# A decoder layer on one core: the feed-forward's bias as two rows of a matmul instead of an addition on VectorE

## The chip, the cores and the metric

The kernel runs on one core of a Trainium2 chip. The metric is the device time of one execution in microseconds (us); of the kernel before there are three runs, 2366.34, 2367.63 and 2368.31 us, with a median of 2367.63 us.

## The reference

Sixty-four sequences `x` of 256 tokens with 256 dimensions go through one decoder layer in float32: causal self-attention with 16 heads and a linear position bias, cross-attention to 120 context tokens, and a feed-forward. Each of the three is added to its input, and each starts with a layer norm.

```python
x = x + attn(layernorm(x))
x = x + xattn(layernorm(x), ctx)
x = x + ffn(layernorm(x))

def ffn(x, weight, aux_weight1, aux_weight2, bias):
    h = x @ weight
    h = h @ aux_weight1
    h = h @ aux_weight2
    return tanh(h + bias)
```

The last block is what the change touches. It has no activation between its three matrices, so the kernel multiplies them into one 256x256 matrix `w_ffn` before the loop. The bias has 256 numbers, one for each output dimension.

## The kernel before

**Tiles and precision.** A sequence is a tile of 128 partitions by 2 blocks by 256. Operands of the matmuls with weights are split into a high part in the matmul's own format (`fp32r`) and the rest, so that such a product is three matmuls: high by high, high by low, low by high. The feed-forward (`tokens_out("FFN", "ffn", ...)`, L545 to L557) is thus 12 matmuls for a sequence: for each of two token blocks `m`, two blocks `k` of the contraction by three parts. They write one PSUM bank of 128x512.

**Order.** The program of each engine is written out by hand: `ORDER` (L65) lists, for TensorE (PE), ScalarE (ACT), VectorE (DVE), GpSimd (POOL) and the DMA queue of SyncE (SP), the items of one step. A step `t` works on several sequences at once: `("FFN", -2, 0)` is the feed-forward of sequence `t-2`, `("MAX", 1, 0)` the first score maximum of sequence `t+1`. Each engine takes its items strictly in this order and waits on semaphores of the others. `walk` (L304) runs the steps from -2 to 65; steps 6 to 61 are a loop of two steps a turn.

**Around the feed-forward, on each engine.** PE: `ATTEND 2`, `FFN`, `XMAX_T`, `MAX 0`, `MAX 1`, `ATTEND 3`, `MAX 2`, `MAX 3`, `MAX 4`, `HEADS_OUT 0`, `MAX 5`, `HEADS_OUT 1`, `XSCORE 0`. DVE: the low part of `XK` (every second step), `FFN` (the bias), `MAX 0` to `MAX 3`, `HEADS_OUT 0` and `1`, `MAX 4`. ACT: `XMAX_T`, `FFN` (tanh), `ATTEND 3`, `XSCORE 0`. POOL: `FFN` (the residual), then the layer norms.

**The feed-forward's path.** PE writes the bank, DVE adds the bias from a copy of it on all 128 partitions and writes `chain_n` in SBUF (L1037), ACT applies tanh in place (L854), POOL adds `chain_n` to the residual `res` (L1137), SP stores. The bank is given back when DVE has read it (`GIVEN_BACK`, L276).

**PSUM banks.** They are rings: three for `MAX` and `XMAX`, two for scores, one for attention outputs (`ATTEND`), two for everything else (`misc`, with `FFN`, `XMAX_T`, `HEADS_OUT`). PE waits at an item until the reader of the bank's last item has signalled (`take_bank`, L284). So `MAX 4` on PE waits for DVE to have reduced `MAX 1`, since both use the same one of three banks.

**Items that the prediction names.** `MAX u` (L581): bf16 scores of some heads, 4 matmuls of 128 columns or 2 of 256; DVE reduces each to row maxima (L962). `XMAX_T` (L614): the transpose of the cross-attention's maxima, copied out by ACT (L846). `ATTEND g` (L641) and `XATTEND g` (L661): float32 products with 32 output partitions each, four of them side by side in the four 32-partition strips of one bank; ACT copies two of them out at once (L821), and `HEADS_OUT` (L675) transposes that copy. `XSCORE` (L631): scores of the cross-attention.

Of the kernel before, what the change touches and what calls it, by code (L numbers as in the profile page):

```python
# [28 lines left out]
F32 = mybir.dt.float32  # L29
F32R = mybir.dt.float32r  # L30
# [76 lines left out]
        ("XMAX", -1, 7), ("XK", 0, 0), ("FFN", -2, 0), ("MAX", 1, 0), ("MAX", 1, 1), ("MAX", 1, 2),  # L107
# [61 lines left out]
def build(nc, x, ctx, wts, bias, alibi, out):  # L169
    turns = bank_turns()  # L170
    with ExitStack() as stack:
# [33 lines left out]
        bo = {n: sb(f"bias_{n}", [P, D]) for n in ("o", "xo", "ffn")}  # L205
# [7 lines left out]
        rsum = sb("rsum", [P, 2, H])  # L213
        half = sb("half", [P, NB])
# [37 lines left out]
        def wait_pair(eng, name, per, i, pairs):  # L252
# [23 lines left out]
            "FFN": ("ffn_taken", 1), "XV": ("xv_taken", 1),  # L276
# [78 lines left out]
        def _(sp):  # L355
# [8 lines left out]
            for n in bo:  # L364
                sp.dma_start(bo[n][:, :], bias[n].rearrange("(a d) -> a d", a=1).broadcast_to([P, D])).then_inc(sem("b_loaded"), 16)
            for n in ("v", "xv"):
                sp.dma_start(bcol[n][:, :], bias[n].rearrange("(a p) -> p a", p=P),
                             allow_slow_non_contiguous=True).then_inc(sem("b_loaded"), 16)
# [100 lines left out]
        def _(pe):  # L469
# [75 lines left out]
            def tokens_out(kind, w, src_t, ready):  # L545

                def f(i, b, _):
                    wait(pe, ready, 1, i, b, 1)
                    bk = blocks(take_bank(pe, kind, i, b))
                    for m in range(NB):  # L550
                        for k in range(NB):
                            for n, (h, wt) in enumerate(((0, w_hi), (0, w_lo), (1, w_hi))):
                                mm = pe.matmul(bk[:, m, :], src_t(h, k)[:, m * P:(m + 1) * P],  # L553
                                               wt[w][:, k, :], start=(k == 0 and n == 0),
                                               stop=(k == NB - 1 and n == 2))
                    mm.then_inc(sem(f"{kind}_pe"), 1)
                return f  # L557
# [179 lines left out]
        def _(act):  # L737
# [31 lines left out]
            def other_weights():  # L769

                for n, nm in enumerate(REST):
                    take_weight(len(FIRST) + n, nm, banks["misc"][(n + 1) % 2])
                act.wait_ge(sem("ctx_zeroed"), 1)
                act.wait_ge(sem("v_ones"), 2)

            def hi(kind, free):
# [3 lines left out]
                def f(i, b, _):  # L780
# [5 lines left out]
                    if isinstance(i, int) and kind in ("K", "Q") and b == 0:  # L786
                        act.wait_ge(sem("alibi_copied"), 1)
                        act.wait_ge(sem("b_loaded"), 16 * 9)
# [65 lines left out]
            def tanh(i, b, _):  # L854
                wait(act, "ffn_taken", 1, i, b, 1)
                act.activation(chain_n[:, :, :], chain_n[:, :, :], ACT.Tanh).then_inc(sem("tanh_done"), 1)  # L856
# [27 lines left out]
        def _(dve):  # L884
            dve.memset(half[:, :], -0.5).then_inc(sem("half_made"), 1)
            dve.memset(k_stack[0][:, :, :].bitcast(F32), 0.0).then_inc(sem("zeroed_dve"), 1)
# [30 lines left out]
            def scale_biases():  # L917

                dve.wait_ge(sem("b_loaded"), 16 * 9)
# [4 lines left out]
            def other_weights():  # L924

                for n, nm in enumerate(REST):
                    weight_rest(len(FIRST) + n, nm, banks["misc"][(n + 1) % 2])

# [108 lines left out]
            def ffn_bias(i, b, _):  # L1037
                wait(dve, "FFN_pe", 1, i, b, 1)
                bk = blocks(bank_of("FFN", i, b))
                dve.tensor_tensor(chain_n[:, :, :], bk,  # L1040
                                  bo["ffn"][:, :].unsqueeze(1).to_broadcast([P, NB, D]), ALU.add)\
                    .then_inc(sem("ffn_taken"), 1)

            def cross_free(i, b):
# [16 lines left out]
                "OUT_PROJ": residual1, "XOUT_PROJ": residual2, "FFN": ffn_bias,  # L1061
# [5 lines left out]
        def _(pool):  # L1067
# [35 lines left out]
            def normalise(kind, src, dst, free, bias_name, biased):  # L1103
# [3 lines left out]
                def f(i, b, _):  # L1107
# [20 lines left out]
                    if bias_name:  # L1128
                        wait(pool, f"{kind}_done", 1, i, b, 1)
                        if isinstance(i, int) and b == 0:  # L1130
                            pool.wait_ge(sem("b_loaded"), 16 * 9)
# [62 lines left out]
```

## Time and profile before

| | |
|---|---|
| time, median of three runs | 2367.63 us (2366.34 to 2368.31) |
| span of the profiled execution, first to last instruction | 2364.1 us |
| PE busy | 2213.3 us, 94% |
| DVE busy | 1708.1 us, 72% |
| ACT busy | 1416.2 us, 60% |
| POOL busy | 718.4 us, 30% |

The page gives the profiled execution's span and no separate device time for it; the median of the runs is 3.5 us above that span. A span counts from the first instruction to the last. Busy time of PE overlaps itself, since matmuls are pipelined: how fast they follow each other is read from the starts in the timeline, not from the durations. A matmul's shape is given as rows of contraction by columns of its weights ("128*32"), and what moves through as partitions by columns ("128x256").

### The profile page before, as it was taken

How to read it: one execution, taken by the hardware profiler on the slowest of the kernel's cores; microseconds unless marked ns; L12 is line 12 of the kernel's file. 1: busy time of each engine (PE TensorE's matmuls, PEld its weight loads, DVE VectorE, ACT ScalarE, POOL GpSimd, SP SyncE). 2: the span in 40 equal slices, each digit the busy share in tenths (PEclk: the TensorE clock that was granted, in tenths of full speed). 3: DMA queues.
4: the chain of work that ended last, by engine and by line, in shares of the span. 5: the costliest groups of instructions: out<-in, count | busy, mean ns of one | idle time of the engine just before them, and what ended most of it. 6: DMA issues, size and time to landing. Idle time of an engine off the chain costs nothing.

```text
span 2364.1 us, 67040 instructions
## 1 busy us (share of the span) xinstructions
PE 2213.3 (94%) x22072; PEld 1844.7 (78%) x22072; DVE 1708.1 (72%) x3710; ACT 1416.2 (60%) x3066; POOL 718.4 (30%) x1372
## 2 busy tenths in 40 slices
PE   4799999999999999999999999999999999999985
PEld 3678878887887888887887888788788788788774
DVE  4477778777777777777877877777777777777762
ACT  2466666666666666666666666666666666666651
POOL 3132332333333233233233233333323323323321
PEclk9899999999999999999999999999999999999995
DMA  6534433433443443443443443343344344344320
GB/s 129 130 89 109 113 100 101 116 101 104 107 110 98 110 114 92 114 111 89 106 120 96 107 107 101 99 118 105 102 109 107 94 110 119 87 114 111 96 76 23
DMA packets 165322, 244.83 MB, mean 104 GB/s; under 512 B 20128, under 2 KB 88464, under 8 KB 162200
## 3 DMA queue, kind: packets, MB, share of 16 engines
q1 hardware_dynamic: 163612, 244.21, 39.4%
q8 instruction: 28, 0.46, 0.1%
q10 hardware_dynamic: 1664, 0.01, 0.0%
q14 instruction: 18, 0.15, 0.0%
HBM read 53.13 MB, written 33.56 MB: 37 GB/s over the span
## 4 chain that ended last, share of the span: by engine, by line
PE 71%; DVE 11%; POOL 7%; issue 5%; ACT 2%; SPq 2%; DMA 1%; POOLq 1%; DVEq 0%; ACTq 0%
PE ps_misc L539 14%; PE ps_misc L553 12%; PE ps_score L628 6%; PE ps_max L610 5%; PE ps_attend L652 4%; PE ps_misc L523 4%; PE ps_misc L682 4%; PE ps_score L627 4%; PE ps_score L637 4%; DVE neg_max_s L973 4%; POOL chain_n L1125 3%; PE ps_max L598 3%; PE ps_misc L697 3%; DVE st_LN L991 2%; PE ps_misc L564 2%
## 5 line engine op out<-in xcount | busy, mean ns | idle before, releaser
L811 ACT ACTIVATE probs<-ps_score 128x384 f32<-128x384 f32 x1024 | 476.3, 495 | 148.8 <-PE ps_score L628 147.8
L973 DVE TENSOR_REDUCE neg_max_s<-ps_max 128x2 f32<-128x512 f32 (+1 forms) x768 | 478.9, 678 | 5.2 <-PE ps_max L592 4.0
L818 ACT ACTIVATE xprobs<-ps_score 120x512 f32<-120x512 f32 x512 | 292.5, 597 | 250.9 <-PE ps_score L637 212.8
L1111 POOL TENSOR_SCALAR ve_LN<-mv_LN 128x2 f32<-128x2 f32 x192 | 37.0, 193 | 1105.5 <-DVE mv_LN L995 1083.2
L981 DVE TENSOR_REDUCE neg_max_x<-ps_max 128x4 f32<-128x480 f32 x512 | 316.5, 650 | 21.8 <-PE ps_max L610 10.0
L628 PE MATMUL ps_score<-q_stack,k_stack 128*128 128x256 f32 x1024 | 316.6, 335 | 0.0
L627 PE MATMUL ps_score<-q_stack,k_stack 128*128 128x128 f32 x1024 | 287.3, 281 | 6.5 <-DMA q_stack<-neg_max_t_s 3.3
L627 PEld LDWEIGHTS ps_score<-q_stack,k_stack 128*128 128x128 f32 x1024 | 195.2, 191 | 40.8 <-issue 18.6
L1139 POOL TENSOR_TENSOR res<-res,chain_n 128x512 f32<-128x512 f32 x64 | 81.5, 1274 | 410.5 <-ACT chain_n L856 410.5
L637 PE MATMUL ps_score<-xq_stack,xk_stack 128*120 128x256 f32 x1024 | 201.9, 309 | 3.9 <-DMA xq_stack<-neg_max_t_x 2.9
L598 PE MATMUL ps_max<-k_stack,q_stack 127*128 127x256 bf16 x1024 | 194.9, 281 | 4.4 <-DVE neg_max_s L973 0.8
L628 PEld LDWEIGHTS ps_score<-q_stack,k_stack 128*128 128x128 f32 x1024 | 196.3, 192 | 0.0
L610 PE MATMUL ps_max<-xk_stack,xq_stack 127*128 127x120 bf16 x2048 | 184.0, 219 | 3.8 <-DMA xq_stack<-q_nat 2.7
L637 PEld LDWEIGHTS ps_score<-xq_stack,xk_stack 128*120 128x120 f32 x1024 | 139.1, 184 | 59.9 <-ACT xprobs L818 27.7
L682 PE MATMUL ps_misc<-ident,heads_t 128*128 128x128 f32 x1024 | 159.3, 279 | 27.5 <-DVE chain_t L947 25.7
L947 DVE TENSOR_TENSOR chain_t<-ps_misc,chain_t 128x512 fp32r<-128x512 f32 x128 | 88.1, 688 | 119.1 <-ACT chain_t L796 116.3
L828 ACT ACTIVATE heads_t<-ps_attend 128x512 f32<-128x512 f32 x256 | 152.7, 597 | 26.1 <-PE ps_attend L671 17.6
L652 PE MATMUL ps_attend<-probs,v_aug 128*32 128x256 f32 x2048 | 164.4, 393 | 0.0
L956 DVE SCALAR_TENSOR_TENSOR q_nat<-ps_misc,bias_xq,q_nat 128x256 fp32r<-128x256 f32 x128 | 56.0, 479 | 136.2 <-ACT q_nat L804 136.2
L671 PE MATMUL ps_attend<-xprobs,xv_aug 120*32 120x256 f32 x2048 | 152.1, 392 | 2.2 <-ACT heads_t L828 1.4
L682 PEld LDWEIGHTS ps_misc<-ident,heads_t 128*128 128x128 f32 x1024 | 116.8, 142 | 46.2 <-DVE chain_t L947 38.4
L1125 POOL TENSOR_SCALAR chain_n<-res,rstd_LN,nmr_LN 128x256 f32<-128x256 f32 x256 | 140.9, 559 | 27.1 <-POOL nmr_LN L1120 27.1
(147 smaller groups left out, 5391.0 us busy)
## 6 DMA issues: line engine op xcount, KB each, us to landing
k_stack<-k_nat SPq DMA_DIRECT2D x192, 256.0 KB, 3.8
q_stack<-q_nat SPq DMA_DIRECT2D x192, 256.0 KB, 3.7
xq_stack<-q_nat SPq DMA_DIRECT2D x192, 256.0 KB, 3.7
xk_stack<-scr_xk SPq DMA_DIRECT2D x192, 128.0 KB, 2.6
x_in<-in_x SPq DMA_DIRECT2D x64, 256.0 KB, 2.7
scr_xk<-k_nat SPq DMA_DIRECT2D x32, 512.0 KB, 3.0
out_y<-res SPq DMA_DIRECT2D x64, 256.0 KB, 2.2
ctx_in<-in_ctx SPq DMA_DIRECT2D x32, 240.0 KB, 3.0
```

Of the source, the lines that this page charges most:

```text
L539: mm = pe.matmul(bk[:, m, :], wt[w][:, k, m * P:(m + 1) * P], src_t(h, k), start=(k == 0 and n == 0), stop=(k == NB - 1 and n == 2))
L553: mm = pe.matmul(bk[:, m, :], src_t(h, k)[:, m * P:(m + 1) * P], wt[w][:, k, :], start=(k == 0 and n == 0), stop=(k == NB - 1 and n == 2))
L598: mm = pe.matmul(two[:, j, :], narrow(qs[0:SHIFT, h, P:T]), narrow(ks[0:SHIFT, h, :]), start=True, stop=True)
L610: mm = pe.matmul(bk[:, j * C:(j + 1) * C], narrow(xq_stack[0:SHIFT, h, qb * P:(qb + 1) * P]), narrow(xk_stack[0:SHIFT, b % 2, h, 0:C]), st ...
L627: pe.matmul(bk[:, P:T], ks[:, h, P:T], qs[:, h, P:T], start=True, stop=True)
L628: pe.matmul(bk[:, T:2 * T], ks[:, h, 0:P], qs[:, h, :], start=True, stop=True)\
L637: mm = pe.matmul(bk[0:C, j * T:(j + 1) * T], xk_stack[:, b % 2, h, 0:C], xq_stack[:, h, :], start=True, stop=True)
L682: mm = pe.transpose(bk[:, g * P:(g + 1) * P], heads_t[:, g, qb * P:(qb + 1) * P], ident[:, :])
L811: act.activation(probs[:, h % 8, :], bank_of("SCORE", i, b, h)[:, P:4 * P], ACT.Exp)\
L818: act.activation(xprobs[0:C, at:at + 2, :], blocks(bank_of("XSCORE", i, b, u))[0:C], ACT.Exp).then_inc(sem("xprobs_ready"), 1)
L973: dve.tensor_reduce(o, ins, AX.X, ALU.max, negate=True).then_inc(sem("max_taken"), 1)
L981: dve.tensor_reduce(neg_max["x"][:, 4 * g:4 * g + 4, qb], bk, AX.X, ALU.max, negate=True).then_inc(sem("xmax_taken"), 1)
```

## The change

The bias is added by PE. Two rows of SBUF, on partitions 64 and 65, hold the high part of the bias and the rest; a matmul with two rows of ones as its weights adds both to every token's sum. It follows the six matmuls of each token block, so a feed-forward has 14 matmuls instead of 12. Tanh reads the PSUM bank itself and gives it back; DVE's item `FFN` is gone. Before the loop ACT makes the high part, DVE the rest and the combined rows in three small instructions, and the DMA of the bias goes to 2 partitions instead of 128.

```diff
     "DVE": (
...
-        ("XMAX", -1, 7), ("XK", 0, 0), ("FFN", -2, 0), ("MAX", 1, 0), ("MAX", 1, 1), ("MAX", 1, 2),
+        ("XMAX", -1, 7), ("XK", 0, 0), ("MAX", 1, 0), ("MAX", 1, 1), ("MAX", 1, 2),
...
+        ffn_rows = sb("ffn_rows", [66, D], F32R)
+        ffn_ones = sb("ffn_ones", [66, P], F32R)[64:66, :]
+        ffn_bias = sb("ffn_bias", [66, D])[64:66, :]
...
-            "FFN": ("ffn_taken", 1), "XV": ("xv_taken", 1),
+            "FFN": ("tanh_done", 1), "XV": ("xv_taken", 1),
...
+            sp.dma_start(ffn_bias, bias["ffn"].rearrange("(a d) -> a d", a=1).broadcast_to([2, D]))\
+                .then_inc(sem("ffn_loaded"), 16)
...
+                    if kind == "FFN" and isinstance(i, int) and b == 0:
+                        pe.wait_ge(sem("ffn_rows_made"), 3)
+                        pe.wait_ge(sem("ffn_ones_made"), 1)
...
-                                               stop=(k == NB - 1 and n == 2))
+                                               stop=(k == NB - 1 and n == 2 and kind != "FFN"))
+                        if kind == "FFN":
+                            mm = pe.matmul(bk[:, m, :], ffn_ones, ffn_rows[64:66, :], start=False, stop=True)
...
+                act.wait_ge(sem("ffn_loaded"), 16)
+                act.activation(ffn_rows[64:66, :], ffn_bias, ACT.Copy).then_inc(sem("ffn_hi"), 1)
...
             def tanh(i, b, _):
-                wait(act, "ffn_taken", 1, i, b, 1)
-                act.activation(chain_n[:, :, :], chain_n[:, :, :], ACT.Tanh).then_inc(sem("tanh_done"), 1)
+                wait(act, "FFN_pe", 1, i, b, 1)
+                act.activation(chain_n[:, :, :], blocks(bank_of("FFN", i, b)), ACT.Tanh)\
+                    .then_inc(sem("tanh_done"), 1)
...
             dve.memset(half[:, :], -0.5).then_inc(sem("half_made"), 1)
+            dve.memset(ffn_ones.bitcast(F32), 1.0).then_inc(sem("ffn_ones_made"), 1)
...
                     weight_rest(len(FIRST) + n, nm, banks["misc"][(n + 1) % 2])
+                dve.wait_ge(sem("ffn_hi"), 1)
+                dve.wait_ge(sem("consts"), 1)
+                rows = ffn_rows[64:66, :]
+                dve.tensor_tensor(ffn_bias, ffn_bias, rows.bitcast(F32), ALU.subtract)\
+                    .then_inc(sem("ffn_rows_made"), 1)
+                dve.wait_ge(sem("ffn_rows_made"), 1)
+                dve.tensor_scalar(ffn_bias, ffn_bias, ident[64:66, 65:66], None, ALU.mult)\
+                    .then_inc(sem("ffn_rows_made"), 1)
+                dve.wait_ge(sem("ffn_rows_made"), 2)
+                dve.scalar_tensor_tensor(out=rows, in0=rows.bitcast(F32), scalar=ident[64:66, 64:65], in1=ffn_bias,
+                                         op0=ALU.mult, op1=ALU.add).then_inc(sem("ffn_rows_made"), 1)
...
-            def ffn_bias(i, b, _):
-                wait(dve, "FFN_pe", 1, i, b, 1)
-                bk = blocks(bank_of("FFN", i, b))
-                dve.tensor_tensor(chain_n[:, :, :], bk,
-                                  bo["ffn"][:, :].unsqueeze(1).to_broadcast([P, NB, D]), ALU.add)\
-                    .then_inc(sem("ffn_taken"), 1)
```

## Rows read from the trace of the kernel before

**Rows 1.** The page: PE's busy time, and the chain that ended last by engine.
```profile
PE 2213.3 (94%) x22072; PEld 1844.7 (78%) x22072; DVE 1708.1 (72%) x3710; ACT 1416.2 (60%) x3066; POOL 718.4 (30%) x1372
...
PE 71%; DVE 11%; POOL 7%; issue 5%; ACT 2%; SPq 2%; DMA 1%; POOLq 1%; DVEq 0%; ACTq 0%
```

**Rows 2.** Waits of PE's weight loads, 200 to 2200 us: total us, times, longest.
```profile
PEld ps_max L598 <- DVE neg_max_s L973: 13.3, 57, 0.2
```

**Rows 3.** The chain in order of time, 1028 to 1034 us: start, us, what.
```profile
1028.95 1.63 PE ps_misc L553 x12
...
1031.23 1.27 DVE neg_max_s L973 x2
...
1032.55 0.40 PE ps_max L598 x2
```

**Rows 4.** Timeline of PE, 1030.2 to 1032.8 us: start, us, instructions.
```profile
1030.29 0.28 PE L553 MATMUL ps_misc<-w_ffn_hi,chain_t 128*128 128x256 f32 x1
1030.41 0.27 PE L618 MATMUL ps_misc<-ident,neg_max_x 128*32 128x128 f32 x1
1030.52 0.39 PE L592 MATMUL ps_max<-k_stack,q_stack 127*128 127x128 bf16 x4
1030.75 0.39 PE L598 MATMUL ps_max<-k_stack,q_stack 127*128 127x256 bf16 x2
1031.07 0.42 PE L652 MATMUL ps_attend<-probs,v_aug 128*32 128x256 f32 x4
1031.31 0.40 PE L652 MATMUL ps_attend<-probs,v_aug 128*32 128x256 f32 x4
1031.52 0.40 PE L656 MATMUL ps_attend<-probs,v_aug 128*32 128x128 f32 x8
...
1032.10 0.39 PE L592 MATMUL ps_max<-k_stack,q_stack 127*128 127x128 bf16 x4
1032.55 0.40 PE L598 MATMUL ps_max<-k_stack,q_stack 127*128 127x256 bf16 x2
1032.79 0.28 PE L682 MATMUL ps_misc<-ident,heads_t 128*128 128x128 f32 x1
```

**Rows 5.** Timeline of DVE in the same step; in brackets the idle time before.
```profile
1030.61 0.69 DVE L1040 TENSOR_TENSOR chain_n<-ps_misc,bias_ffn 128x512 f32<-128x512 f32 x1 [0.70 <-PE ps_misc L553]
1031.21 2.47 DVE L973 TENSOR_REDUCE neg_max_s<-ps_max 128x4 f32<-128x512 f32 x4
```

**Rows 6.** Timeline of ACT in the same step.
```profile
1030.71 0.27 ACT L850 ACTIVATE neg_max_t_x<-ps_misc 32x128 fp32r<-32x128 f32 x1 [2.26 <-PE ps_misc L618]
1031.33 0.63 ACT L856 ACTIVATE chain_n<-chain_n 128x512 f32<-128x512 f32 x1 [0.35 <-DVE chain_n L1040]
1031.99 0.60 ACT L828 ACTIVATE heads_t<-ps_attend 128x512 f32<-128x512 f32 x1
```

**Rows 7.** Timeline of PE where strips of 32 columns end (ATTEND 2, XATTEND 0).
```profile
1028.88 0.38 PE L553 MATMUL ps_misc<-w_ffn_hi,chain_t 128*128 128x256 f32 x1
1029.11 0.28 PE L553 MATMUL ps_misc<-w_ffn_lo,chain_t 128*128 128x256 f32 x1
...
1036.12 0.40 PE L671 MATMUL ps_attend<-xprobs,xv_aug 120*32 120x256 f32 x4
1036.45 0.38 PE L637 MATMUL ps_score<-xq_stack,xk_stack 128*120 128x256 f32 x1
```

**Rows 8.** Weight loads of two lines: ns min/median/max, first and last start.
```profile
L618 PEld LDWEIGHTS ps_misc<-ident,neg_max_x x64: 94/94/102, 117.9 to 2324.8; 128*32 128x32 f32 x64
...
L553 PEld LDWEIGHTS ps_misc<-w_ffn_hi,chain_t x512: 186/188/330, 153.3 to 2358.1; 128*128 128x128 f32 x171
```

**Rows 9.** DVE before the loop (timeline), and an operation of 256 elements a partition.
```profile
49.82 7.26 DVE L973 TENSOR_REDUCE neg_max_s<-ps_max 128x4 f32<-128x512 f32 x12 [0.56 <-PE ps_max L592]
...
L1016 DVE TENSOR_TENSOR chain_n<-ps_misc,rsum x256: 423/424/426, 87.6 to 2341.8; 128x256 f32<-128x256 f32 x128
```

**Rows 10.** Timeline of the kernel's end.
```profile
2358.12 0.41 PE L553 MATMUL ps_misc<-w_ffn_lo,chain_t 128*128 128x256 f32 x1
...
2358.33 0.41 PE L553 MATMUL ps_misc<-w_ffn_hi,chain_t 128*128 128x256 f32 x1
2358.79 0.69 DVE L1040 TENSOR_TENSOR chain_n<-ps_misc,bias_ffn 128x512 f32<-128x512 f32 x1 [3.02 <-PE ps_misc L553]
```

More of the change, by code:

```diff
@@ L204, in build @@
         ctx_in = sb("ctx_in", [C, 2, D])
-        bo = {n: sb(f"bias_{n}", [P, D]) for n in ("o", "xo", "ffn")}
+        bo = {n: sb(f"bias_{n}", [P, D]) for n in ("o", "xo")}
+        ffn_rows = sb("ffn_rows", [66, D], F32R)
         bcol = {n: sb(f"bias_{n}", [P, NB]) for n in ("q", "k", "v", "xq", "xk", "xv")}
@@ L787, in f @@
                         act.wait_ge(sem("alibi_copied"), 1)
-                        act.wait_ge(sem("b_loaded"), 16 * 9)
+                        act.wait_ge(sem("b_loaded"), 16 * 8)
                         act.wait_ge(sem("b_scaled"), 1)
@@ L917, in scale_biases @@
             def scale_biases():
-                dve.wait_ge(sem("b_loaded"), 16 * 9)
+                dve.wait_ge(sem("b_loaded"), 16 * 8)
                 dve.tensor_scalar(bcol["q"][:, :], bcol["q"][:, :], SCALE["q"], None, ALU.mult)
@@ L1060, in _ @@
                                          cross_free),
-                "OUT_PROJ": residual1, "XOUT_PROJ": residual2, "FFN": ffn_bias,
+                "OUT_PROJ": residual1, "XOUT_PROJ": residual2,
             })
@@ L1130, in f @@
                         if isinstance(i, int) and b == 0:
-                            pool.wait_ge(sem("b_loaded"), 16 * 9)
+                            pool.wait_ge(sem("b_loaded"), 16 * 8)
                         pool.tensor_tensor(src[b % 2][:, :, :], src[b % 2][:, :, :],
```

## The prediction, made before the changed kernel was run

> **What bounds the kernel now.** I read the page first, then the waits, then one step of the chain in order of time, then the timeline of that step engine by engine. The page shows PE busy for 94% of the span and 71% of the chain that ended last on it [rows 1]: what takes PE time is paid, unless PE waits just behind it. DVE has 72% of busy time and 11% of the chain. So an instruction taken off DVE is worth nothing by itself; it counts only where PE waits for DVE. The waits of PE's weight loads name one such place close to the change: `MAX` matmuls (L598) wait for DVE's maxima (L973) 13.3 us in 57 steps, 0.23 us a step [rows 2]. The chain in order of time shows which one it is: it leaves PE at the end of the feed-forward, passes to DVE, runs through two reductions there, and comes back to PE at 1032.55 [rows 3]. That is `MAX 4`, which needs the bank of `MAX 1`.
>
> The timeline says how large this wait is. `MAX 3` starts at 1032.10; four matmuls of that shape take 0.23 us from start to start (1030.52 to 1030.75), so PE is free at 1032.33 and waits 0.22 us until 1032.55 [rows 4]. DVE is late because the bias occupies it from 1030.61, and the first reduction starts at 1031.21 [rows 5]. The inputs of that reduction were there before: the last matmul of `MAX 0` starts 0.06 before 1030.75 and lasts about 0.22 us, so about 1030.95 [rows 4].
>
> **The change part by part.**
>
> *Taken off DVE:* 0.69 us a step [rows 5], of which 1030.95 to 1031.21, 0.26 us, stands between PE and `MAX 4`. Whether it becomes a gain depends on when PE itself gets there.
>
> *Added to PE:* two matmuls of 256 columns a feed-forward. In the stream of L553 and L618 such a matmul takes 0.12 us from start to start (1030.29 to 1030.41) [rows 4], so at least 0.24 us a step if they join the stream like any other. But they contract over 2 rows on partitions 64 and 65; all their neighbours use the array's full height. No matmul before has so few rows. The nearest thing in the trace is the other dimension: `ATTEND` and `XATTEND` use strips of 32 columns, and around them the stream breaks.
>
> - Going in: the pair of L598 in front of `ATTEND 3` takes 0.32 us to the next start (1030.75 to 1031.07), the same pair in front of a full-height L682 takes 0.24 (1032.55 to 1032.79) [rows 4]: 0.08 us.
> - Coming out: the last four of `XATTEND 0` start at 1036.12 and the next full matmul at 1036.45, 0.33 us [rows 7], where one such four follows another in 0.21 (1031.31 to 1031.52) [rows 4] or 0.24: about 0.10 us.
> - The first full matmul behind it: 0.23 us to the next (1028.88 to 1029.11) [rows 7] instead of 0.12, since its own weights were not loaded ahead: 0.11 us.
>
> The transpose L618, which also has 32 columns, joins without any break (0.11 us to the next, [rows 4]), so it isn't a small shape as such that costs, but working in strips. I take the two-row matmul as a strip of rows, and price it as going in and out of strips: own time 0.12, going in 0.08, its own 128 columns of weights not loaded ahead 0.11, coming out 0.10, weights of the next matmul 0.11, together 0.52 us for the first token block. Behind the second comes L618, whose load of 32 columns is 94 ns against 188 [rows 8], half: 0.46 us. Sum 0.98, and I take 0.95 us, as the steps were read at 0.01 and some overlap. The ends: nothing, if they run beside their neighbours as the four strips do; 0.24 us if they join the stream; 1.1 us if every term is a tenth larger.
>
> The Trainium skill, page "TensorEngine Tiling (Array Packing)", section Key Properties, says that changing the tiling mode, not only the tile, drains the engine. The breaks at `ATTEND` agree with that for strips of columns; for strips of rows no run here shows it. By this rule the sum is the one with breaks; without it, the one of 0.24 us.
>
> *What PE's 0.95 us does to the step.* PE would reach `MAX 4` at 1032.33 + 0.95 = 1033.28, 0.73 us later than before. DVE: `MAX 0` is ready at 1030.95 + 0.95 = 1031.90, the reduction starts 0.69 us later than before, so it hides just below PE's own delay. ACT: `ATTEND 3` ends at 1031.92 (1031.52 + 0.40, [rows 4]) + 0.95 = 1032.87, ACT's copy of it takes 0.60 [rows 6], so `HEADS_OUT` can start at about 1033.53, where it started at 1032.79 [rows 4]: 0.74 us. So of 0.95 us, 0.22 is absorbed in the old wait, and 0.73 to 0.74 us a step are lost. Behind `HEADS_OUT` PE runs on into `XSCORE` and the projection, from whose end the chain goes on to the next layer norm, so nothing there takes it back.
>
> *Tanh.* It reads PSUM instead of SBUF: 0.63 us [rows 6], and a copy of the same shape out of PSUM takes 0.60 in the same rows, so no change in length. It stands behind the copy of `XMAX_T` in ACT's order, which ends 0.57 us after 1030.41, and can start at about 1031.0 + 0.95, and ends near 1032.6, before ACT needs `ATTEND 3` at 1032.87. The bank is now held until then; its next user is `HEADS_OUT 0`, which waits for a later ACT item anyway. Nothing for either. If tanh were 0.3 us longer, it would delay the copy of `ATTEND 3` by a few hundredths at most. POOL's residual starts later by less than the step shifts; DVE's `HEADS_OUT`, which waits for it, shifts with the step: nothing.
>
> *Before the loop.* DVE gets three dependent instructions on 2 partitions and 256 elements, 0.42 us each by the nearest row [rows 9], with some 0.15 us between them: 1.6 us. DVE stood idle 0.56 us there, and then comes a run of twelve maxima that paces PE [rows 9]: +1.1 us, once. The DMA of the bias replaces another at the same place of SP's queue: nothing, or half a us gained. The ones on DVE at the start: under 0.1 us.
>
> *At the end.* The last feed-forward is followed by DVE's 0.69 us [rows 10], which goes: -0.7 us. The matmuls there follow each other in 0.21 us (2358.12 to 2358.33), so two of them with breaks cost 1 to 1.5 us: +0.5 us.
>
> *The sum.* A feed-forward is followed by `MAX` of a further sequence in steps 2 to 62, 61 of them: 61 x 0.74 = 45 us, and with 1.1 and 0.5, 46 to 47 us. Against the profiled span that is 2364.1 + 46 = 2410; the median of the runs is 3.5 us above that span, and the predicted time is 2367.6 + 46, rounded to **2413 us**.
>
> **The rivals.**
>
> *The rows join the stream without a break.* For it: 127, 120 and 128 rows mix freely in the trace, and L618 with 32 columns joins too. Against: none of these is a strip. Then PE is at `MAX 4` at 1032.33 + 0.24 = 1032.57, 0.02 later than before; `MAX 0` is ready at 1031.19 instead of the old start of 1031.21, so DVE is no help and no harm; ACT's copy ends near 1032.78 and `HEADS_OUT` starts near 1032.82 to 1032.85, 0.03 to 0.06 later. The bias would have moved into a wait. 61 x 0.02 to 0.06, and 1 us before the loop: 2369 to 2373 us.
>
> *A part of the break.* The strip is entered and left, but weights are loaded ahead: 2 x (0.12 + 0.08 + 0.10) = 0.6 us, less 0.22: 0.38 us a step, 2392 us; with only one of the two breaks 0.2 us, 2380.
>
> *Faster.* The rows run beside their neighbours, as four strips of `ATTEND` share one 0.21 us [rows 4]. Then PE is at `MAX 4` at 1032.33, and DVE has `MAX 1` reduced 0.26 us earlier, by 1032.29: the old wait of 0.22 us vanishes, 61 x 0.22 = 13 us: 2355 us. It decides as soon as both matmuls cost less than about 0.15 us of PE together. Against it: neighbours use all rows and the same bank, and nothing in full height overlaps in these rows.
>
> **How the numbers follow.** Full break 0.58 (own range 2393 to 2422, with a price a step between 0.42 and 0.88), part of it 0.12 (2377 to 2393), no break 0.20 (2366 to 2373), faster 0.10 (2352 to 2362). What a measurement can tell from no change is 0.2%, 4.7 us. No break divides into 0.14 within that and 0.06 slower. So slower 0.76, same 0.14, faster 0.10. The range from 2367 to 2421 leaves out the faster case and the edges, under 2 in 10.
>
> **What would show it.** In the changed timeline: how long the start of the two-row matmul stands behind the one before it (0.2 against 0.12), and the one after it behind that (0.3 against 0.12); if both are 0.12, the forecast's price is wrong. PE's wait of L598 for L973 should be gone from the waits or moved to `HEADS_OUT` waiting for ACT's copy. The loop's two steps should be 1.5 us longer together. DVE should start `MAX 0` straight from PE. The prediction is wrong if the two-row matmuls keep the pace of the stream.

## The result, and the profile after

The changed kernel takes 2421.16 us (median of 4 runs, 2420.31 to 2422.34), the kernel before beside it 2367.19 us (4 runs, 2366.34 to 2368.31). The ratio is 1.0226, with a 95% interval of 1.0213 to 1.0239: slower by 54 us, where 45 us were forecast (2413 us); the time lies at the upper edge of the forecast's range, 2421 us. The profiled execution took 2421.79 us with a span of 2420.0 us, 55.9 us more than the span before.

The page of the changed kernel, PE's busy time and the chain that ended last by engine [rows 1]:

```profile
PE 2276.8 (94%) x22200; PEld 1874.0 (77%) x22200; DVE 1676.5 (69%) x3650; ACT 1405.3 (58%) x3067; POOL 716.3 (30%) x1372
...
PE 78%; DVE 7%; POOL 7%; issue 4%; ACT 2%; SPq 1%; DMA 1%; POOLq 0%; DVEq 0%; ACTq 0%
```

PE has 128 instructions more, two for each of 64 feed-forwards, and 64 us more of busy time; DVE has 32 us less. PE's share of the chain rose from 71% to 78%, DVE's fell from 11% to 7%. The work that left DVE counted only where PE waited for it; what came to PE is on the path in nearly every step.

The timeline of the same step as in [rows 4 to 7], now 23 us later (start, us, engine, instructions; PEld is the load of weights):

```profile
1050.91 0.38 PE L561 MATMUL ps_misc<-w_ffn_hi,chain_t 128*128 128x256 f32 x1
...
1051.37 0.19 PEld L561 LDWEIGHTS ps_misc<-w_ffn_lo,chain_t 128*128 128x128 f32 x1
1051.48 0.28 PE L561 MATMUL ps_misc<-w_ffn_lo,chain_t 128*128 128x256 f32 x1
...
1051.60 0.28 PE L561 MATMUL ps_misc<-w_ffn_hi,chain_t 128*128 128x256 f32 x1
1051.81 0.18 PEld L565 LDWEIGHTS ps_misc<-ffn_rows,ffn_ones 2*128 2x128 f32 x1
1051.81 0.38 PE L565 MATMUL ps_misc<-ffn_rows,ffn_ones 2*128 2x256 f32 x1
1052.12 0.19 PEld L561 LDWEIGHTS ps_misc<-w_ffn_hi,chain_t 128*128 128x128 f32 x1
1052.12 0.39 PE L561 MATMUL ps_misc<-w_ffn_hi,chain_t 128*128 128x256 f32 x1
...
1052.34 0.28 PE L561 MATMUL ps_misc<-w_ffn_lo,chain_t 128*128 128x256 f32 x1
...
1052.82 0.28 PE L561 MATMUL ps_misc<-w_ffn_hi,chain_t 128*128 128x256 f32 x1
...
1053.03 0.38 PE L565 MATMUL ps_misc<-ffn_rows,ffn_ones 2*128 2x256 f32 x1
...
1053.34 0.28 PE L628 MATMUL ps_misc<-ident,neg_max_x 128*32 128x128 f32 x1
...
1053.46 0.40 PE L602 MATMUL ps_max<-k_stack,q_stack 127*128 127x128 bf16 x4
...
1053.83 0.57 ACT L868 ACTIVATE chain_n<-ps_misc 128x512 f32<-128x512 f32 x1
1053.89 2.63 DVE L998 TENSOR_REDUCE neg_max_s<-ps_max 128x4 f32<-128x512 f32 x4 [1.96 <-PE ps_max L602]
...
1054.47 0.40 PE L666 MATMUL ps_attend<-probs,v_aug 128*32 128x128 f32 x8
...
1054.93 0.60 ACT L840 ACTIVATE heads_t<-ps_attend 128x512 f32<-128x512 f32 x1 [0.53 <-PE ps_attend L666]
1055.04 0.39 PE L602 MATMUL ps_max<-k_stack,q_stack 127*128 127x128 bf16 x4
...
1055.27 0.39 PE L608 MATMUL ps_max<-k_stack,q_stack 127*128 127x256 bf16 x2
1055.58 0.42 PEld L692 LDWEIGHTS ps_misc<-ident,heads_t 128*128 128x128 f32 x4 [0.22 <-ACT heads_t L840]
1055.59 0.66 PE L692 MATMUL ps_misc<-ident,heads_t 128*128 128x128 f32 x4
...
1056.08 0.39 PE L608 MATMUL ps_max<-k_stack,q_stack 127*128 127x256 bf16 x2
```

The starts show the price. The two-row matmul L565 starts 0.21 us behind the one before it (1051.60 to 1051.81), the next one 0.31 behind that (1052.12), and the one after it 0.22 later (1052.34); between full-height matmuls further into the stream the pitch is 0.12. The weights are seen too: inside the stream they are loaded 0.11 us ahead of their matmul (1051.37 for 1051.48), at the two-row matmul and at the one behind it only when the matmul itself starts. The second one costs 0.21 in and 0.31 out, then L628 is followed at 0.12, as before. From its first matmul to `XMAX_T` the feed-forward takes 1053.34 - 1050.91 = 2.43 us, where it took 1030.41 - 1028.88 = 1.53 [rows 4, 7]: **+0.90**.

`MAX 4` (1055.27) follows `MAX 3` (1055.04) without a wait; the 0.22 us of before [rows 4] are gone. But `HEADS_OUT 0` (L692) now stands at a wait, for ACT's copy, which began at 1054.93. From `XMAX_T` to `HEADS_OUT 0` it is 2.25 us, before 2.38: **-0.13**, that is -0.22 and +0.09. From there to `MAX 5` it is 0.49, before 0.44 (1032.79 to 1033.23): **+0.05**, since after the wait the second transpose's weights are not loaded ahead. Together +0.82 us a step. The waits of PE's weight loads, 200 to 2200 us, show the exchange:

```profile
PEld ps_misc L692 <- DVE chain_t L972: 32.6, 56, 0.7
...
PEld ps_misc L692 <- ACT heads_t L840: 11.8, 55, 0.2
```

The line of [rows 2], 13.3 us in 57 waits for DVE, has no successor, and in its place stand 11.8 us in 55 waits for ACT. The next turn of the loop confirms the step: `XMAX_T` two steps on starts at 1125.09 instead of 1100.51, so two steps take 71.75 us instead of 70.10.

**Where the 55.9 us lie,** by the starts of `XMAX_T` in both traces: 61 steps +49.3; the first interval, before them, +1.0; the last interval +2.8; before the first `XMAX_T` +2.2; behind the last one +0.55.

### The profile page after: what moved, and what is told of

It is laid out like the page before. It is cut to its first block, busy times and chain, and to the rows that moved or that the text cites. A ratio compares the mean times of both kernels' runs of the same rounds, so it can differ in the third digit from the quotient of the medians.

```text
span 2420.0 us, 67239 instructions
## 1 busy us (share of the span) xinstructions
PE 2276.8 (94%) x22200; PEld 1874.0 (77%) x22200; DVE 1676.5 (69%) x3650; ACT 1405.3 (58%) x3067; POOL 716.3 (30%) x1372
## 4 chain that ended last, share of the span: by engine, by line
PE 78%; DVE 7%; POOL 7%; issue 4%; ACT 2%; SPq 1%; DMA 1%; POOLq 0%; DVEq 0%; ACTq 0%
PE ps_misc L544 14%; PE ps_misc L561 13%; PE ps_score L638 6%; PE ps_attend L662 6%; PE ps_max L620 5%; PE ps_misc L692 5%; PE ps_misc L528 4%; PE ps_max L608 4%; PE ps_score L637 4%; PE ps_score L647 4%; POOL chain_n L1143 3%; PE ps_misc L707 3%; PE ps_max L602 3%; PE ps_attend L666 2%; DVE st_LN L1016 2%
## 5 line engine op out<-in xcount | busy, mean ns | idle before, releaser
L998 DVE TENSOR_REDUCE neg_max_s<-ps_max 128x2 f32<-128x512 f32 (+1 forms) x768 | 485.0, 680 | 131.5 <-PE ps_max L602 126.7
L692 PE MATMUL ps_misc<-ident,heads_t 128*128 128x128 f32 x1024 | 163.1, 283 | 26.2 <-DVE chain_t L972 24.8
L692 PEld LDWEIGHTS ps_misc<-ident,heads_t 128*128 128x128 f32 x1024 | 116.1, 142 | 54.6 <-DVE chain_t L972 37.4
```

Source lines behind the costliest of these rows:

```text
L692: mm = pe.transpose(bk[:, g * P:(g + 1) * P], heads_t[:, g, qb * P:(qb + 1) * P], ident[:, :])
L998: dve.tensor_reduce(o, ins, AX.X, ALU.max, negate=True).then_inc(sem("max_taken"), 1)
```

## The experiments

The theory: a matmul with fewer rows than its neighbours breaks the stream on both sides, and this alone makes the loss; DVE's relief is worth little. Its rivals: the place on partitions 64 and 65, the two more matmuls as such, the number of them, or a loss elsewhere than on PE. All runs together, each ratio to runs of the kernel before made beside it (medians 2365.77 to 2368.93 us). "A step" is the median difference to the kernel before of the intervals between starts of `XMAX_T`, in one profiled execution of each kernel; within a trace, eight in ten of these differences lie within 0.04 us of the median:

| | time, us | ratio to before, 95% | a step, us |
|---|---|---|---|
| changed | 2421.16 | 1.0213 to 1.0239 | +0.82 |
| full_height | 2376.06 | 1.0025 to 1.0053 | +0.145 |
| rows_at_0 | 2421.37 | 1.0208 to 1.0242 | +0.83 |
| half_height | 2420.84 | 1.0209 to 1.0243 | +0.83 |
| no_addition | 2358.26 | 0.9946 to 0.9975 | -0.09 |
| rows_and_addition | 2421.73 | 1.0211 to 1.0245 | +0.83 |
| one_wide | 2388.12 | 1.0073 to 1.0107 | +0.35 |
| one_wide_full | 2377.59 | 1.0028 to 1.0062 | +0.16 |
| changed_split | 2417.83 | 1.0196 to 1.0230 | +0.81 |
| changed_split_self | 2415.34 | 1.0190 to 1.0218 | +0.75 |
| folded | 2362.74 | 0.9963 to 0.9983 | -0.09 |
| folded_split | 2363.72 | 0.9967 to 0.9985 | -0.11 |
| folded_split_self | 2357.36 | 0.9951 to 0.9978 | -0.17 |

### The height of the bias matmul

**full_height**: the changed kernel with 128 rows of ones, and zeros in the other 126 rows of the bias.

```diff
-        ffn_rows = sb("ffn_rows", [66, D], F32R)
+        ffn_rows = sb("ffn_rows", [P, D], F32R)
...
-        ffn_ones = sb("ffn_ones", [66, P], F32R)[64:66, :]
+        ffn_ones = sb("ffn_ones", [P, P], F32R)[:, :]
...
+            dve.memset(ffn_rows[:, :].bitcast(F32), 0.0).then_inc(sem("ffn_ones_made"), 1)
...
-                            mm = pe.matmul(bk[:, m, :], ffn_ones, ffn_rows[64:66, :], start=False, stop=True)
+                            mm = pe.matmul(bk[:, m, :], ffn_ones, ffn_rows[:, :], start=False, stop=True)
```

> The changed kernel with the bias matmul in the array's full height: 128 rows of ones as weights, and a tile of 128 rows that is zero but for the two rows of the bias. Number, columns and place of the matmuls are the same. Theory (strips of rows): the price is in going in and out of a strip, so each such matmul costs 0.12 us from start to start, like its neighbours, the feed-forward grows by 0.24 us instead of 0.90, most of it goes into PE's old wait for the maxima, and a step is 0.02 to 0.06 us longer than before: 62 steps give 1 to 4 us, and with some 3 us before and behind the loop the time is 2369 to 2375 us. Rival (more work): two more matmuls that add to the same bank cost 0.9 us whatever their height: 2421 us. Rival (tanh from PSUM, or the bank held until tanh): the loss has nothing to do with the matmuls' shape: 2421 us.

Measured 2376.06 us (2375.78 to 2378.32), 45 us less than the changed kernel by the height alone. PE's timeline of the same step:

```profile
1035.14 0.28 PE L561 MATMUL ps_misc<-w_ffn_hi,chain_t 128*128 128x256 f32 x1
1035.26 0.28 PE L565 MATMUL ps_misc<-ffn_rows,ffn_ones 128*128 128x256 f32 x1
1035.38 0.28 PE L561 MATMUL ps_misc<-w_ffn_hi,chain_t 128*128 128x256 f32 x1
...
1036.09 0.28 PE L565 MATMUL ps_misc<-ffn_rows,ffn_ones 128*128 128x256 f32 x1
1036.21 0.27 PE L628 MATMUL ps_misc<-ident,neg_max_x 128*32 128x128 f32 x1
...
1038.44 0.66 PE L692 MATMUL ps_misc<-ident,heads_t 128*128 128x128 f32 x4
1038.94 0.39 PE L608 MATMUL ps_max<-k_stack,q_stack 127*128 127x256 bf16 x2
```

The bias matmul is now one of the stream, 0.12 in and 0.12 out. A part of the expectation missed: the time lies just above its range and the step is +0.145. `HEADS_OUT 0` starts 2.23 us behind `XMAX_T` instead of 2.38, and `MAX 5` 0.50 behind that instead of 0.44: +0.24 - 0.15 + 0.06 = +0.15. The wait for ACT (11.7 us in 56 waits, 200 to 2200 us) takes back part of what the vanished wait for DVE gives, and the expectation had not counted it. Since this kernel keeps the two matmuls, tanh from PSUM and the longer hold of the bank, none of the three makes these 45 us.

**rows_at_0** and **half_height**: the two rows on partitions 0 and 1; and 64 rows on partitions 64 to 127, 62 of them zeros.

```diff
# rows_at_0
-        ffn_rows = sb("ffn_rows", [66, D], F32R)
+        ffn_rows = sb("ffn_rows", [2, D], F32R)
...
-        ffn_ones = sb("ffn_ones", [66, P], F32R)[64:66, :]
+        ffn_ones = sb("ffn_ones", [2, P], F32R)[0:2, :]
...
# half_height
-        ffn_rows = sb("ffn_rows", [66, D], F32R)
+        ffn_rows = sb("ffn_rows", [P, D], F32R)
...
-        ffn_ones = sb("ffn_ones", [66, P], F32R)[64:66, :]
+        ffn_ones = sb("ffn_ones", [P, P], F32R)[64:128, :]
...
```

> The changed kernel with the two rows of ones and of the bias on partitions 0 and 1 instead of 64 and 65. Theory (strips of rows): it is the height that makes a strip, not its place: 0.21 us going in, 0.31 coming out, 2421 us within 3. Rival (the place): a strip that starts at partition 0 joins the stream like the 120 and 127 rows that start there: 2369 to 2375 us.

> The changed kernel with the bias matmul over 64 rows, partitions 64 to 127: 64 rows of ones, and zeros but for two rows of the bias. It tells whether a strip of half the array breaks the stream too. Theory (any height that works in strips is a strip): 0.21 us going in, 0.31 coming out as with two rows: 2419 to 2423 us. Rival (only heights of 32 rows or less break): 2374 to 2378 us, as in full height.

Measured 2421.37 us (2418.47 to 2422.77) and 2420.84 us (2419.60 to 2422.53): both like the changed kernel. PE's timeline of half_height:

```profile
1052.81 0.28 PE L561 MATMUL ps_misc<-w_ffn_hi,chain_t 128*128 128x256 f32 x1
1053.02 0.38 PE L565 MATMUL ps_misc<-ffn_rows,ffn_ones 64*128 64x256 f32 x1
1053.33 0.39 PE L561 MATMUL ps_misc<-w_ffn_hi,chain_t 128*128 128x256 f32 x1
1053.55 0.28 PE L561 MATMUL ps_misc<-w_ffn_lo,chain_t 128*128 128x256 f32 x1
```

0.21, 0.31 and 0.22, the same three numbers as with two rows. The place of the two rows does not count, and 64 rows cost what 2 do. Being less than the neighbours' height is not enough for a break: matmuls of 127 rows (L602, 0.12 behind L628 in the first timeline) and of 120 (the transposes of the context, four in 0.34 us from 989.67 in the trace of before) make none. Where between 64 and 120 rows the break begins, no run shows.

### What the addition on DVE was worth

**no_addition** is the kernel before without DVE's item; it leaves the bias out. **rows_and_addition** keeps DVE's addition and adds the two-row matmuls, with zeros in the rows.

```diff
# no_addition
-        ("XMAX", -1, 7), ("XK", 0, 0), ("FFN", -2, 0), ("MAX", 1, 0), ("MAX", 1, 1), ("MAX", 1, 2),
+        ("XMAX", -1, 7), ("XK", 0, 0), ("MAX", 1, 0), ("MAX", 1, 1), ("MAX", 1, 2),
...
-                act.activation(chain_n[:, :, :], chain_n[:, :, :], ACT.Tanh)
+                act.activation(chain_n[:, :, :], blocks(bank_of("FFN", i, b)), ACT.Tanh)
# rows_and_addition
+            dve.memset(ffn_rows[64:66, :].bitcast(F32), 0.0).then_inc(sem("ffn_ones_made"), 1)
...
+                        if kind == "FFN":
+                            mm = pe.matmul(bk[:, m, :], ffn_ones, ffn_rows[64:66, :], start=False, stop=True)
```

> The kernel before without VectorE's addition, tanh straight from PSUM, and no matmul in its place: the bias is left out of the result. It shows what taking the addition off VectorE is worth alone. Theory: PE's wait of 0.22 us a step for the maxima goes; HEADS_OUT then waits for ACT's copy of ATTEND 3, which comes only a little earlier, so 0.15 to 0.20 us a step remain: 62 steps give 9 to 12 us, and 0.7 at the end: 2354 to 2358 us. Rival (VectorE is not on the path): 2366 to 2368 us. Rival (the whole 0.69 us of the addition is on the path): 62 x 0.69 = 43 us: 2324 us.

> The kernel before, with VectorE's addition and tanh from SBUF as they were, and the two matmuls of two rows on partitions 64 and 65 added to the feed-forward, with zeros in the place of the bias. It shows what the matmuls cost alone. Theory: the feed-forward is 0.9 us longer; VectorE's addition starts when it ends, and the wait for the maxima stays but is shorter, since XMAX_T starts late behind the strip; HEADS_OUT comes about where it comes in the changed kernel, where ACT's copy holds it. So a step is 0.80 to 0.84 us longer than before, like the changed kernel: 2420 to 2427 us. Rival (the relief of VectorE is worth its 0.22 us in the changed kernel too): 62 x 0.22 = 13 us more than the changed kernel: 2432 to 2437 us.

Measured 2358.26 us (2357.60 to 2359.96) and 2421.73 us (2420.15 to 2422.43). With the two-row matmuls in, DVE's addition costs nothing that can be measured: +0.83 a step with it, +0.82 without. Alone, its removal gives 0.09 us a step, where 0.15 to 0.20 was expected. PE's weight loads of no_addition, waits from 200 to 2200 us, say why:

```profile
PEld ps_misc L682 <- ACT heads_t L828: 11.9, 57, 0.2
```

It is the same wait for ACT as in the changed kernel, in 57 steps. The 0.22 us that DVE cost were not all there to be won: with DVE out of the way ACT's copy holds `HEADS_OUT 0`, which starts 2.23 us behind `XMAX_T` instead of 2.38, 0.15 earlier, and `MAX 5` gives 0.06 of that back, as in full_height.

### One matmul instead of two

**one_wide** adds the bias of both token blocks by one two-row matmul of 512 columns ahead of the twelve; **one_wide_full** does the same at full height.

```diff
+                    if kind == "FFN":
+                        pe.matmul(bk, ffn_ones, ffn_rows[64:66, :].unsqueeze(1).to_broadcast([2, NB, D]),
+                                  start=True, stop=False, skip_group_check=True)
...
-                        if kind == "FFN":
-                            mm = pe.matmul(bk[:, m, :], ffn_ones, ffn_rows[64:66, :], start=False, stop=True)
...
```

> The changed kernel with one bias matmul a feed-forward instead of two: 512 columns, two rows on partitions 64 and 65, ahead of the twelve others, so right behind ATTEND 2. Theory (strips): the strip is entered once, and from another strip, whose end was paid before as well: going in and the end of ATTEND together are one break as before, then its own weights not loaded ahead 0.10, 512 columns 0.21, coming out 0.09, and the first feed-forward matmul's weights, which were not loaded ahead before either: 0.41 us in place of 0.90. Of that the old wait takes 0.22 and HEADS_OUT's wait for ACT gives 0.14 back: 0.33 us a step, 62 steps give 20 us, and some 3 us at both ends: 2389 to 2394 us. Rival (price by the column: 512 columns cost what two times 256 do): 2421 us.

> The same single matmul of 512 columns ahead of the others, in full height (128 rows of ones, zeros but for two rows of the bias). Theory (strips): no break, 0.21 us of columns as in the full-height pair, and the weights not loaded ahead behind ATTEND are those of this matmul instead of the next one's: like full_height, 2374 to 2377 us. Rival (behind ATTEND a wide first matmul costs more, or less, than a pair at the end): outside 2372 to 2380 us.

Measured 2388.12 us (2387.05 to 2389.31) and 2377.59 us (2376.62 to 2378.99): one_wide's step of 0.35 us is near the expected 0.33 and its time 0.9 us below its range, one_wide_full is 0.6 us above its range. PE's timeline of one_wide, then of one_wide_full:

```profile
1037.19 0.49 PE L559 MATMUL ps_misc<-ffn_rows,ffn_ones 2*128 2x512 f32 x1
1037.61 0.38 PE L564 MATMUL ps_misc<-w_ffn_hi,chain_t 128*128 128x256 f32 x1
```

```profile
1034.08 0.50 PE L559 MATMUL ps_misc<-ffn_rows,ffn_ones 128*128 128x512 f32 x1
1034.41 0.28 PE L564 MATMUL ps_misc<-w_ffn_hi,chain_t 128*128 128x256 f32 x1
```

The next matmul starts 0.42 us behind the two-row one and 0.33 behind the full one, so coming out costs 0.09; the late weights of the matmul after it cost 0.10 more (the step from it to the next is 0.22 in one_wide, 0.12 in one_wide_full). The feed-forward of one_wide takes 1039.14 - 1037.19 = 1.95 us to `XMAX_T`, +0.42 to before, less than half of the two narrow ones' +0.90, though as many columns go through the array. So the price belongs to the change of height and not to the columns. Going in is free here, behind the strips of `ATTEND 2`: the wide matmul starts 0.33 us behind the last group of `ATTEND 2` (0.34 in one_wide_full), as the first matmul of the feed-forward does in the trace of before (1028.55 to 1028.88).

### The wait behind it

If `HEADS_OUT 0` waits for ACT's copy of two pairs of heads, it should gain from a copy in two token halves, since it needs the first half alone. **changed_split** does so in the changed kernel, for self- and cross-attention.

```diff
+                    if g == 3:
+                        act.activation(heads_t[:, 2:4, 0:P], bk[:, :, 0:P], ACT.Copy).then_inc(sem(taken + "_half"), 1)
+                        act.activation(heads_t[:, 2:4, P:T], bk[:, :, P:T], ACT.Copy).then_inc(sem(taken), 1)
...
                     if qb == 0:
-                        wait(pe, taken, 2, i, b, 2)
+                        wait(pe, taken, 2, i, b, 1)
+                        wait(pe, taken + "_half", 1, i, b, 1)
+                    else:
+                        wait(pe, taken, 2, i, b, 2)
```

> The changed kernel with one edit on ACT: the copy of the second pair of attention outputs is made in two halves of 128 tokens, and HEADS_OUT 0 waits for the first half only. It tests the term that came out larger than forecast: 0.82 us a step measured against 0.74. Theory: HEADS_OUT waits for ACT's copy, about 0.09 us beyond the forecast's moment, and since it waits, the weights of its second matmul aren't loaded ahead, 0.05 us more. With half the copy to wait for both go: 0.14 us less a step, 62 steps give 9 us: 2411 to 2414 us. Rival (the missing 0.08 us is elsewhere, in the strips or in VectorE's maxima): 2420 to 2422 us.

Measured 2417.83 us (2416.36 to 2421.72), and only 0.01 us a step less than the changed kernel: missed. The trace shows the gain and its loss. The wait for ACT at `HEADS_OUT 0` is gone and PE runs 0.08 us ahead through the score, the projection and the layer norm; then this is given back at the second cross-attention transpose, `XHEADS_OUT 1`. The waits of PE and its weight loads there, 200 to 2200 us:

```profile
PEld ps_misc L695 <- issue: 36.0, 56, 0.7
...
PE ps_misc L695 <- DVE chain_t L980: 26.5, 56, 0.5
```

The changed kernel has 32.6 us at this place, and 21.6 for PE itself: 0.06 to 0.09 us a step more. The split had put a second wait ahead of `XHEADS_OUT 1` too. Either this was the cause, or DVE's work there was the next bound in any case. **changed_split_self** tells them apart: it splits the self-attention alone and leaves the cross-attention's copy and wait as they were (the cut below is against changed_split).

```diff
-                    if g == 3:
+                    if g == 3 and kind == "ATTEND":
...
+                    if kind == "XHEADS_OUT":
+                        if qb == 0:
+                            wait(pe, taken, 2, i, b, 2)
-                    if qb == 0:
+                    elif qb == 0:
                         wait(pe, taken, 2, i, b, 1)
                         wait(pe, taken + "_half", 1, i, b, 1)
```

> The changed kernel with ScalarE's copy of the second pair of self-attention heads in two token halves, and HEADS_OUT 0 waiting for the first half only; the cross-attention's copy and its wait stay as they are in the changed kernel. Theory (in changed_split the 0.08 us won at HEADS_OUT was given back by the second wait that the split also put ahead of XHEADS_OUT 1): the win stays, the step is 0.07 to 0.08 us shorter than in the changed kernel, about +0.74 us against before; 62 steps x 0.08 = 5 us, 2415 to 2418. Rival (VectorE's work at XHEADS_OUT was the next bound in any case): the step is +0.81 to 0.82 as in changed_split, 2419 to 2422.

Measured 2415.34 us (2412.76 to 2417.41), +0.75 us a step. The win stays. The same two views:

```profile
PEld ps_misc L698 <- DVE chain_t L983: 32.6, 56, 0.7
...
PE ps_misc L698 <- DVE chain_t L983: 21.6, 56, 0.5
```

Both are at the changed kernel's values again, and the wait for `heads_t` is absent. The two kernels differ in the cross-attention's copy too, but not in what it brings: `XHEADS_OUT 0` starts 14.74 us behind `XMAX_T` in both, and DVE's item ahead of `XHEADS_OUT 1` ends 16.26 us behind it in both. From there to `XHEADS_OUT 1` it is 0.15 us with the extra wait and 0.06 without (medians of 54 steps). So the wait for ACT cost 0.07 us a step, and the extra wait on PE's queue had cost as much as the split gave. The times alone don't tell the two apart, as the intervals of their ratios overlap; the step and these starts do.

### The bias without any instruction in the loop

**folded** puts the bias into the weights. The layer norm's rows have a mean of zero. If each column of `w_ffn` is shifted to sum to zero and then gets bias/256 in all its 256 rows, and the layer norm adds 1 to its output, the product is the old one plus the bias. The shift is made on the first of the three matrices, the 1 goes into a constant that POOL adds anyway. DVE's addition goes, and PE has no instruction more in the loop. Before the loop DVE makes the shift, and PE adds the bias to the product of the weights with two float32 matmuls of full height.

```diff
+                dve.tensor_reduce(f0_mean[:, :], f0_t, AX.X, ALU.add, negate=True).then_inc(s, 1)
...
+                for k in range(NB):
+                    dve.tensor_scalar(f0_t[:, k, :], f0_t[:, k, :], f0_mean[:, k:k + 1], None, ALU.add).then_inc(s, 1)
...
+                    if fold:
+                        mm = pe.matmul(bk[:, m, :], fold_k[:, :], bo["ffn"][:, :], start=False, stop=True)
...
-                    pool.tensor_scalar(nmr[:, :], mr[:, :], -1.0, 0.0, ALU.mult, ALU.add).then_inc(sem(s), 1)
+                    pool.tensor_scalar(nmr[:, :], mr[:, :], -1.0, 1.0 if kind == "LN3" else 0.0, ALU.mult, ALU.add).then_inc(sem(s), 1)
```

> The kernel before with the feed-forward's bias computed by no instruction in the loop. Layer norm's output has a mean of zero over the 256 dimensions, so a number that is the same in all rows of a column of the weights changes nothing; and if 1 is added to that output, a column is multiplied by 1 in all 256 rows. So each column of the combined weights gets its mean taken off and the bias divided by 256 put in before the loop, POOL adds 1 in an instruction that the layer norm has anyway, tanh reads PSUM, and VectorE's addition is gone. Theory (taking the addition off VectorE alone is worth what no_addition shows, 0.09 us a step, since HEADS_OUT waits for ACT): as no_addition, plus up to 1 us before the loop: 2356 to 2361 us. Rival (the offset costs something in the loop): 2366 us or more.

**folded_split** and **folded_split_self** add the two splits of above to it.

> The folded kernel with ACT's copy of the second pair of attention outputs in two halves and HEADS_OUT 0 waiting for the first half only. Theory: then PE's old wait of 0.22 us for the maxima is gone and no new one takes its place: 62 x 0.22 to 0.24 = 14 to 15 us less than before, 1 us at the ends: 2351 to 2355 us. Rival (the next wait is close behind: XSCORE for its DMA, or the transposes of the heads for VectorE): no better than folded, 2356 to 2361 us.

> The kernel with the bias folded into the weights, and the same split in the self-attention alone. Theory: the step is 0.16 to 0.18 us shorter than before (0.09 of folded and 0.07 to 0.08 of the split), 5 us less than folded, 2357 to 2360. Rival (bound at XHEADS_OUT in any case): step -0.10 as in folded_split, 2361 to 2364.

Measured 2362.74 us (9 runs, 2361.60 to 2366.09), 2363.72 us (11 runs, 2358.73 to 2365.43) and 2357.36 us (5 runs, 2356.21 to 2359.39). All three beat both kernels. folded has the expected step, -0.09, but its time lies 1.7 us above its range: its first `XMAX_T` comes 6.7 us later than before, where up to 1 us ahead of the loop was expected. folded_split missed its expectation for the reason of changed_split: `XHEADS_OUT 1` starts 0.15 us behind DVE there too, in the other two 0.06. folded_split_self came out as expected. PE's timeline of folded_split_self:

```profile
1027.32 0.27 PE L625 MATMUL ps_misc<-ident,neg_max_x 128*32 128x128 f32 x1
...
1029.47 0.60 PE L695 MATMUL ps_misc<-ident,heads_t 128*128 128x128 f32 x4
1029.96 0.40 PE L605 MATMUL ps_max<-k_stack,q_stack 127*128 127x256 bf16 x2
```

`XMAX_T` to `HEADS_OUT 0` is 2.15 us instead of 2.38: the whole 0.22 of the old wait is won. `MAX 5` follows 0.49 behind it instead of 0.44 and starts 0.06 behind the end of DVE's reduction of `MAX 2`, so it now stands at DVE, and 0.17 a step remains. The interval of the ratio, 0.9951 to 0.9978, overlaps with that of folded; what shows the split's worth is the step, -0.17 against -0.09.

## Why the prediction was right, and where its sum was not

The direction and the likeliest case, a full break on both sides, were right; the time came out 8 us above the forecast. By its steps:

- **The price of the two matmuls: right, 0.90 where 0.95 was taken.** Going in 0.09 (0.08 forecast), coming out with the late weights of its own 0.19 (0.21), the next matmul's weights 0.10 (0.11). At the second, L628 pays 0.01 for its weights where half of 0.11 was forecast. The reading of the strips of 32 columns in `ATTEND` [rows 4, 7] as a price for strips of rows was an analogy; full_height and half_height show it to hold: 0.12 at 128 rows, 0.21 in and 0.31 out at 64 and at 2. The Trainium skill, page "TensorEngine Tiling (Array Packing)", section Key Properties, says that changing the tiling mode drains the engine. These breaks agree with it for rows; the draining itself no row shows. The Trainium skill, page "TensorE: Matmul & The Clock Gate", section "Why this matters for your kernels", says that a single matmul of 32 rows takes as long as one of 128. No matmul here has 32 rows of contraction; between neighbours of full height, one of 2 rows takes 0.41 to 0.50 us of the stream in these traces, one of 128 rows 0.12.
- **The 0.22 us that the old wait absorbs: right.** `MAX 4` no longer waits, and DVE starts `MAX 0` straight from PE (the row of 1053.89).
- **What a step loses: mis-sized, 0.82 where 0.73 to 0.74 was forecast.** The forecast saw `HEADS_OUT 0` come to stand at ACT's copy, but put that at the same moment at which PE would arrive. It let the copy begin at the modelled end of `ATTEND 3`, 0.40 us behind the start of its last matmuls; the copy begins 0.46 behind it (1054.47 to 1054.93), as the rows of before had shown (1031.52 to 1031.99 in [rows 4, 6]). And it forgot that the transposes after a wait have no weights loaded ahead, 0.05. A price taken 0.05 too high hid part of both. changed_split_self shows the wait to be real.
- **The count: two of 64 feed-forwards were left out of the sum.** The 61 steps brought 49.3 us where 45 were forecast. The first interval has a feed-forward as well, +1.0. The last interval costs +2.8, and PE is at its lower clock there: in the rows of the changed kernel below the two-row matmul has 0.34 in and 0.51 out, and the next 0.38.

```profile
2376.04 0.58 PE L561 MATMUL ps_misc<-w_ffn_hi,chain_t 128*128 128x256 f32 x1 [0.61 <-DVE chain_t L972]
...
2377.27 0.41 PE L561 MATMUL ps_misc<-w_ffn_hi,chain_t 128*128 128x256 f32 x1
2377.61 0.58 PE L565 MATMUL ps_misc<-ffn_rows,ffn_ones 2*128 2x256 f32 x1
2378.12 0.58 PE L561 MATMUL ps_misc<-w_ffn_hi,chain_t 128*128 128x256 f32 x1
2378.50 0.41 PE L561 MATMUL ps_misc<-w_ffn_lo,chain_t 128*128 128x256 f32 x1
...
2380.21 0.40 PE L628 MATMUL ps_misc<-ident,neg_max_x 128*32 128x128 f32 x1
```

  That feed-forward takes 4.17 us to `XMAX_T`, before 2.73 (2322.17 to 2324.90): +1.44. The other 1.4 us of this interval go with PE at 1.2 GHz for longer, as a window of the changed kernel shows (us, PE busy, PEld, DVE, ACT, POOL, granted clock, DMA share, GB/s):

```profile
2370.00:2374.00 4.00, 3.28 (x27) 2.62 (x28) 2.89 (x7) 0.00 (x0) 2.37 (x6) 0.50 0.00 0
```

  For the same work, 2316 to 2320 us, the kernel before was granted 0.92. How much of this the change brings is open: the same interval costs +1.85 us in full_height, without a break, and -0.15 in no_addition.
- **Tanh: right, it costs nothing.** Out of PSUM it takes 0.57 us (0.63 before, [rows 6]), and ACT is idle for 0.53 before it needs `ATTEND 3` (the rows of 1053.83 and 1054.93).
- **The end: right**, +0.55 where +0.5 was forecast.
- **Before the loop: +2.2 us in the profile where +1.1 was forecast**, and its cause is not settled. DVE's three instructions are there:

```profile
48.94 0.42 DVE L945 TENSOR_TENSOR ffn_bias<-ffn_bias,ffn_rows 2x256 f32<-2x256 f32 x1
...
49.77 0.48 DVE L951 SCALAR_TENSOR_TENSOR ffn_rows<-ffn_rows,ident,ffn_bias 2x256 fp32r<-2x256 f32 x1
50.28 7.26 DVE L998 TENSOR_REDUCE neg_max_s<-ps_max 128x4 f32<-128x512 f32 x12
```

  They take 1.3 us, and the maxima start 0.46 later than in [rows 9]. Then PE's granted clock is 0.50 from 50 to 58 us, before it was 0.63 and 1.00. But no_addition, which changes nothing there, has its first `XMAX_T` 1.6 us later too, and the three folded kernels, with one beginning, have it 6.7, 4.7 and 2.0 us later. One profile doesn't tell this term.
- **The base.** The forecast added its sum to the median of before, 3.5 us above the profiled span. After, the median stands 1.2 us above it. By luck this hid 2.3 of the 10 us by which the sum fell short (46 forecast, 55.9 measured between the spans).

The rivals: no break (2369 to 2373) is what full_height does, at 2376, so its price for the joining was right but for the wait for ACT. A part of the break is excluded by the rows of 1051.81 and 1052.12, where the weights come late and both sides are paid. The faster case needed rows that run beside their neighbours; no row of any trace shows that.

## What to carry to other kernels

A matmul with 64 rows or 2 between matmuls of full height costs the stream 0.4 to 0.5 us here, at a granted clock of 1.00 (2.4 GHz), where a full one costs 0.12: fill it with zeros to full height, put it where a break is paid already, or fold it into an operand that is multiplied anyway. A wait that ends on one engine is worth only the distance to the next one; read who holds the engine next (here ACT's copy: without DVE's wait of 0.22 us `HEADS_OUT 0` came only 0.15 earlier) and shorten both together, on the one item where it binds, since an added wait on PE's queue elsewhere took it back. Count every occurrence of the changed item, the first and last ones too, and price those at the clock that PE has there.

## What the runs showed of the hardware

- A matmul of 64 rows breaks the stream just as one of 2 rows does (0.21, 0.31, 0.22 us), and two rows on partitions 0 and 1 cost what they cost on 64 and 65 (+0.83 and +0.82 us a step); matmuls of 120, 127 and 128 rows follow each other without a break.
- The break is a price for each change, not for columns: 512 columns in one two-row matmul, behind `ATTEND 2`, added 0.42 us, twice 256 columns 0.90.
- A wait that has long been met, put ahead of a transpose on PE, made it start 0.15 us behind the end of the DVE item that it really waits for, instead of 0.06 (changed_split, changed_split_self).
- At a granted clock of 0.50 (1.2 GHz) the break is 0.34 in and 0.51 out, 1.6 times that at 1.00.
